# A four-layer graph network on one core: rows gathered in three bf16 parts, two-step maxima, and blocks turned on TensorE

## What was changed

- Before the first aggregation, x is split into three bf16 parts (high, middle, low) by ScalarE and GpSimd and stored as rows of 1,536 bytes instead of 1,024; the first dense stage does the same with its result. `aggregate` gathers these rows, and sums them with three bf16 matmuls into one PSUM bank. Two banks alternate; the second shares a bank with the last count chunk, so the order of the counts changes and two waits are added.
- Gathers in `aggregate` and `attend` are written out for all batches, and take their indices from the full table with constant offsets; the copies of the indices are gone.
- VectorE loads the accumulator places of two pairs at a time.
- In `attend` the scores of a batch are turned as one block of 64 rows (pair and head) by 128 edges. Each row's first and last segment maxima are found, laid out by pair, summed on TensorE to 8 rows of 16, scanned both ways, spread back to 64 rows by TensorE, and used as starts of two scans of 128 over all 64 rows. The masks for this come from longer tables.
- In `neighbour_sums` the transposing DMA is gone: the columns are loaded plainly in blocks of 128 x 128, made f32 by ScalarE, turned by TensorE four at a time into one PSUM bank, and added to the rows by VectorE in seven pieces.

```diff
+            for n in range(5):
+                part = x_parts[:, n % 2, :, :].bitcast(BF16)
+                rest = x_rest[:, n % 2, :, :]
+                pool.wait_ge(high_ready, n + 1)
+                if n >= 2:
+                    pool.wait_ge(low_ready, n - 1)
+                pool.tensor_tensor(rest, x_rows(n), part[:, :, 2 * D:3 * D], ALU.subtract).then_inc(rest_ready, 1)
+                pool.wait_ge(middle_ready, n + 1)
+                pool.tensor_tensor(rest, rest, part[:, :, D:2 * D], ALU.subtract).then_inc(last_rest_ready, 1)
...
+                done(dve.tensor_copy(masks[0:m, c, 1:P], bias_rows[0:m, c, 1:P]))
+                dve.tensor_tensor_scan(to_last[:, ::-1], fresh[:, 1:P + 1][:, ::-1], fresh[:, 1:P + 1][:, ::-1], 0.0,
+                                       ALU.min, ALU.min)
+                done(dve.tensor_tensor_scan(to_first, fresh[:, 0:P], fresh[:, 0:P], 0.0, ALU.min, ALU.min))
...
-        part = t.ps[0][:, 0:cols]
+        def part(j):
+            return t.ps[0][:, 0:cols] if j % 2 == 0 else t.ps[1 + SHARED][:, P:P + cols]
...
         def _(pool):
-            def step(i, slot):
-                if not isinstance(i, int) or i >= SLOTS:
+            for i in range(NBATCH):
+                slot = i % SLOTS
+                if i >= SLOTS:
                     pool.wait_ge(part_done, (i - SLOTS + 1) * G)
-                pool.tensor_copy(t.index[:, slot, :], t.src_i[:, bass.ds(i * G, G)]).then_inc(index_copied, 1)
-                pool.wait_ge(index_copied, i + 1)
-                pool.sem_inc(index_taken, 1)
                 for j in range(G):
-                    pool.indirect_dma_start(t.rows[:, slot, j, 0:width], None, table,
-                                            bass.IndirectOffsetOnAxis(t.index[:, slot, j:j + 1], 0)
+                    k = i * G + j
+                    pool.indirect_dma_start(t.rows[:, slot, j, 0:3 * width // 2], None, table,
+                                            bass.IndirectOffsetOnAxis(t.src_i[:, k:k + 1], 0)
                                             ).then_inc(gathered[slot], 16)
-            over_batches(pool, step)
...
@@ -634,12 +697,23 @@
                     k = i * G + j
                     if j % HG == 0:
                         pe.wait_ge(onehot_ready, 2 * i + j // HG + 1)
-                    if in_loop(i) or k >= 1:
+                    two_back(pe, added, k)
+                    if j == G - 1:
+                        pe.wait_ge(merged, (i + 1) * len(ON_DVE))
+                    parts = t.rows[:, slot, j, :].bitcast(BF16)
+                    sums = part(j)
+                    pe.matmul(sums, onehot[:, j // HG, j % HG, :], parts[:, 2 * width:2 * width + cols],
+                              start=True, stop=False, skip_group_check=True)
+                    pe.matmul(sums[:, 0:width], onehot[:, j // HG, j % HG, :], parts[:, width:2 * width],
+                              start=False, stop=False, skip_group_check=True)
+                    pe.matmul(sums[:, 0:width], onehot[:, j // HG, j % HG, :], parts[:, 0:width],
+                              start=False, stop=True, skip_group_check=True).then_inc(part_done, 1)
+                    if j < 5:
+                        count(i, slot, j)
+                    if j == G - 2:
                         pe.wait_ge(added, k)
-                    pe.matmul(part, onehot[:, j // HG, j % HG, :], t.rows[:, slot, j, 0:cols],
-                              start=True, stop=True, skip_group_check=True).then_inc(part_done, 1)
-                    if j < NC:
-                        count(i, slot, j)
+                        count(i, slot, SHARED)
+                        count(i, slot, 5)
...
-                    if not isinstance(k, int) or k >= 1:
-                        at = place(k - 1)
-                        add(k - 1, at)
+                    if not isinstance(k, int) or k >= 2:
+                        if j % 2 == 0:
+                            at_pair = [place(k - 2), place(k - 1)]
+                        add(k - 2, j, at_pair[j % 2])
...
+                    if j == 7:
+                        merge(i, slot, SHARED)
...
-            pool.wait_ge(mean_ready, NB)
-            pool.memset(t.acc[:, :], 0.0)
+            def step(b, par):
+                if started(b):
+                    pool.wait_ge(mean_ready, b + 1)
+                    pool.memset(t.acc[:, bass.ds(b * W, W)], 0.0)
+                if started(b, 4):
+                    o = b - 4
+                    pool.wait_ge(high_ready, o + 1)
+                    if o >= RING:
+                        pool.wait_ge(low_ready, o - RING + 1)
+                    pool.tensor_tensor(x1_rest[:, o % RING, :], t.x[:, o * D:(o + 1) * D], parts[:, o % RING, 2 * D:3 * D],
+                                       ALU.subtract).then_inc(rest_ready, 1)
...
-                sp.dma_start(fresh[:, slot % 2, 0:G * P],
-                             d.bias[bass.ds(i * G * P, G * P)].partition_broadcast(H)
+                sp.dma_start(masks[:, slot % 2, :], d.masks[bass.ds(i * G, G), :, :].rearrange("k h n -> (k h) n")
+                             ).then_inc(fresh_loaded[slot % 2], 16)
+                sp.dma_start(links[:, slot % 2, 0:2 * G], d.links[bass.ds(i * 2 * G, 2 * G)].partition_broadcast(H)
                              ).then_inc(fresh_loaded[slot % 2], 16)
             over_batches(sp, step)
...
         @block.gpsimd
         def _(pool):
-            def step(i, slot):
-                if in_loop(i) or i >= SLOTS:
+            for i in range(NBATCH):
+                slot = i % SLOTS
+                if i >= SLOTS:
                     pool.wait_ge(part_done, (i - SLOTS + 1) * G)
-                pool.tensor_copy(t.index[:, slot, :], t.src_i[:, bass.ds(i * G, G)]).then_inc(index_copied, 1)
-                pool.wait_ge(index_copied, i + 1)
-                pool.sem_inc(index_taken, 1)
                 for j in range(G):
+                    k = i * G + j
                     pool.indirect_dma_start(t.rows[:, slot, j, :], None, d.kv,
-                                            bass.IndirectOffsetOnAxis(t.index[:, slot, j:j + 1], 0)
+                                            bass.IndirectOffsetOnAxis(t.src_i[:, k:k + 1], 0)
                                             ).then_inc(gathered[slot], 16)
-            over_batches(pool, step)
...
-            def turn_scores(b, par, half):
-                pe.wait_ge(score_ready, b * (G // 2) + (half + 1) * (HG // 2))
-                if in_loop(b) or 2 * b + half >= 1:
-                    pe.wait_ge(run_max_ready, 2 * b + half)
-                for j in range(HG):
-                    col = (half * HG + j) * H
-                    mm = pe.transpose(score_bank[0:H, j * P:(j + 1) * P], scores[:, par, col:col + H], t.ident[:, :])
-                mm.then_inc(score_turned, 1)
+            def turn_scores(b, par):
+                pe.wait_ge(score_ready, (b + 1) * (G // 2))
+                if in_loop(b) or b >= 1:
+                    pe.wait_ge(seg_max_ready, b)
+                pe.sem_inc(waited, 1)
+                pe.transpose(score_rows, scores[:, par, :], t.ident[:, :]).then_inc(score_turned, 1)
+
+            def turn_ends(b):
+                pe.wait_ge(laid_out_ready, b + 1)
+                pe.sem_inc(waited, 1)
+                pe.matmul(end_rows, own_head[:, :], laid_out[:, :, :].rearrange("p j t -> p (j t)"),
+                          start=True, stop=True).then_inc(ends_turned, 1)
+
+            def turn_limits(b):
+                pe.wait_ge(full_ready, b + 1)
+                pe.matmul(limit_rows, head_own[:, :, :].rearrange("p j h -> p (j h)"), full_max[:, :],
...
-                for j in range(G):
-                    mm = pe.transpose(max_cols[:, j * H:(j + 1) * H], seg_max[:, j * P:(j + 1) * P],
-                                      t.ident[0:H, 0:H])
+                mm = pe.transpose(max_cols, seg_max, t.ident[0:GH, 0:GH])
                 if in_loop(b) or b >= 1:
-                    mm = pe.transpose(old_max, run_max[:, 1 - par, G * P - 1:G * P], t.ident[0:H, 0:H])
+                    mm = pe.transpose(old_max, chain_max[:, 1 - par, 2 * G - 1:2 * G], t.ident[0:H, 0:H])
...
                     if j == 2 and has_batch(i - 2):
-                        turn_scores(i - 2, slot % 2, 1)
-                    if j == HG + 2 and has_batch(i - 1):
-                        turn_scores(i - 1, 1 - slot % 2, 0)
+                        turn_scores(i - 2, slot % 2)
+                    if j == 3 and has_batch(i - 2):
+                        turn_ends(i - 2)
                     if j == 4 and has_batch(i - 2):
+                        turn_limits(i - 2)
+                    if j == 5 and has_batch(i - 2):
                         turn_max(i - 2, slot % 2)
...
-            def first_scan(b, par):
-
...
+            def find_ends(b, par):
+
...
+                first, last = masks[:, par, P + 1:2 * P + 1], masks[:, par, 2 * P + 1:ROW]
```

(169 more changed lines are left out.)

169 lines of the change are left out of this document (121 added, 48 removed).

## What the kernel has to compute

```python
x = layernorm(x + L0(x)); x = layernorm(x + L1(x)); x = layernorm(x + L2(x)); x = layernorm(x + L3(x))

# L0: mean over the edges that end at a node
agg = segment_sum(x[src], dst); counts = segment_sum(ones, dst)
relu(where(counts > 0, agg / counts, agg) @ W.T + b)
# L1: the same mean, then
out = mean @ W_l.T + b_l + x @ W_r.T
out = out / norm(out, rows); relu(batchnorm(out) * gamma + beta)
# L2: two attention layers, then relu(h @ w1 + b1) @ w2 + b2
q, k, v = h @ Wq, h @ Wk, h @ Wv              # 8 heads of 32
e = sum(q[dst] * k[src], -1) / sqrt(32)
a = exp(e - segment_max(e, dst)[dst]); alpha = a / (segment_sum(a, dst)[dst] + 1e-9)
h = layer_norm(segment_sum(v[src] * alpha, dst) @ Wo + h, g, b)
# L3: edges in both directions
z = x @ w1.T + b1
out = x @ w0.T + b0;  out[:, 0:128] += segment_sum(z[src], dst) + segment_sum(z[dst], src)
```

## Where the time went without the edit

| | us |
|---|---|
| median of 3 runs | 4216.77 |
| lowest, highest | 4213.64, 4222.16 |
| the profiled execution | 4218.31 |
| its span | 4216.3 |
| PE busy in the span | 3373.9 (80%) |
| DVE busy | 3101.6 (74%) |
| POOL busy | 1859.1 (44%) |
| ACT busy | 1710.1 (41%) |

### Profiler output for the unedited kernel

How to read it: one execution, slowest core, us unless ns; L and a number is a source line. 1 busy time by engine, 2 the same in 40 slices (tenths; PEclk the granted TensorE clock), 3 DMA queues, 4 the chain that set the end, 5 groups by cost and what they waited for, 6 DMA issues and landing times. The chain is left out here.

```text
span 4216.3 us, 77285 instructions
## 1 busy us (share of the span) xinstructions
PE 3373.9 (80%) x15062; PEld 2137.3 (51%) x15063; DVE 3101.6 (74%) x6431; ACT 1710.1 (41%) x4220; POOL 1859.1 (44%) x1890
## 2 busy tenths in 40 slices
PE   3999998688888972887888878688888878769797
PEld 2555554344444451755555555465555545449744
DVE  4777776776666637299999999739999999862366
ACT  0677776366666632333333332133333333223201
POOL 1777775377666500255555553025555555300000
PEclk8999999899999996899889898698888898869999
DMA  1444444244444401355444443044444444300294
GB/s 50 154 152 155 158 157 141 72 154 150 143 143 143 138 26 39 113 140 136 128 134 132 126 137 89 18 130 135 132 129 131 131 132 129 87 25 18 58 286 106
DMA packets 244750, 501.57 MB, mean 119 GB/s; under 512 B 113793, under 2 KB 140630, under 8 KB 244502
## 3 DMA queue, kind: packets, MB, share of 16 engines
q0 software_dynamic: 106496, 330.67, 28.8%
q1 hardware_dynamic: 134496, 165.40, 11.6%
q10 hardware_dynamic: 3510, 3.20, 0.2%
HBM read 368.55 MB, written 110.11 MB: 114 GB/s over the span
## 5 line engine op out<-in xcount | busy, mean ns | idle before, releaser
L1322 POOL DMA_INDIRECT rows<-dram_kv,index x832 | 913.4, 1098 | 319.1 <-issue 234.4
L627 PE MATMUL bank<-src_onehot_a,dst_onehot_a 128*128 128x512 fp8e4 (+1 forms) x3640 | 840.8, 362 | 0.0
L1381 PE MATMUL bank<-rows,edge_node 128*128 128x264 f32 x1664 | 631.9, 467 | 129.0 <-DVE acc L1548 128.2
L639 PE MATMUL bank<-rows,onehot_a 128*128 128x257 f32 (+1 forms) x1664 | 542.6, 408 | 153.6 <-DVE acc L733 127.4
L733 DVE TENSOR_TENSOR acc<-bank,acc 128x257 f32 (+1 forms) x832 | 352.7, 424 | 424.5 <-PE bank L639 384.4
L1345 PE MATMUL bank<-queries,node_edge 128*128 x1664 | 613.1, 456 | 48.5 <-DVE s L1466 12.2
L603 POOL DMA_INDIRECT rows<-in_x,index x416 | 450.6, 1083 | 159.4 <-issue 116.2
L627 PEld LDWEIGHTS bank<-src_onehot_a,dst_onehot_a 128*128 128x128 bf16 x3640 | 348.2, 99 | 339.5 <-issue 21.2
L603 POOL DMA_INDIRECT rows<-dram_x,index x416 | 432.3, 1039 | 159.2 <-issue 116.5
L639 PEld LDWEIGHTS bank<-rows,onehot_a 128*128 128x128 f32 x1664 | 289.6, 193 | 342.7 <-DVE acc L733 242.6
L1345 PEld LDWEIGHTS bank<-queries,node_edge 128*128 128x128 f32 x1664 | 315.7, 218 | 242.9 <-issue 218.4
(11 more groups left out here) (254 smaller groups left out, 4591.2 us busy)
## 6 DMA issues: line engine op xcount, KB each, us to landing
dram_edge_counts<-row_counts SPq DMA_DIRECT2D x104, 800.0 KB
rows<-dram_edge_counts SPq DMA_DIRECT2D x25, 800.0 KB, 4.7
rows<-dram_kv,index POOLq DMA_INDIRECT x832
dram_kv<-kv_out SPq DMA_DIRECT2D x50, 260.0 KB, 2.0
rows<-in_x,index POOLq DMA_INDIRECT x416
rows<-dram_x,index POOLq DMA_INDIRECT x416
dram_x<-x SPq DMA_DIRECT2D x50, 128.0 KB, 1.7
fresh<-dram_segment_bias SPq DMA_DIRECT2D x104, 32.0 KB
```

Source lines behind the costliest of these rows:

```text
L627: mm = pe.matmul(counts(c), dst_onehot[:, ring, n, :], src_onehot[:, ring, n, :].bitcast(F8)[:, edges(c)], start=c in ON_DVE and n == 0, s ...
L639: pe.matmul(part, onehot[:, j // HG, j % HG, :], t.rows[:, slot, j, 0:cols], start=True, stop=True, skip_group_check=True).then_inc(part_d ...
L1322: pool.indirect_dma_start(t.rows[:, slot, j, :], None, d.kv, bass.IndirectOffsetOnAxis(t.index[:, slot, j:j + 1], 0)).then_inc(gathered[sl ...
L1381: pe.matmul(t.ps[3 + j % 2][:, 0:W], onehot[:, slot, j, :], t.rows[:, slot, j, 0:W], start=True, stop=True).then_inc(part_done, 1)
```

## Expected

It took GpSimd's gathers, with TensorE nearly as full, to bound the first aggregation, and VectorE to bound attention. Its terms, -80 - 100 - 240 + 110 + 10 = -300 us, gave 3,920 us, range 3,810 to 4,060.

## Timing with the edit

Run time went up by 6.9%.

The kernel after takes 4511.56 us (median of 4, 4501.84 to 4515.16) against 4218.57 us before: a ratio of 1.069, with a 95% interval of 1.067 to 1.071. It is 7% slower. Its profiled span is 4513.4 us.

A forecast was written before the change was run, and what follows sets the result against it.

The forecast's parts named there:

- Paired loads give a little.: Attention: loading accumulator places two at a time gives a little back, inside the 240 us saved over both layers.
- Two-step maxima, 240 us over both attentions.: Attention, limited by VectorE at 16.4 us a batch: shorter scans save 2.2 us a batch; 240 us in all over both layers.
- Aggregations, 80 and 100 us.: First aggregation falls from 11.9 to 10.4 us a batch, 80 us saved; the second, with longer batches, saves 100 us.
- TensorE's own term: Aggregation: three bf16 matmuls take 0.38 us instead of 0.64 us a pair, so TensorE gives back 2.1 us a batch.
- Gathers of 9.4 us a batch.: First aggregation: written-out gathers on GpSimd without index copies leave about 8 x 1.1 + 0.6 = 9.4 us a batch.
- Neighbour sums, 110 us.: Neighbour sums, TensorE already full: 625 new transposes at 0.15 us add 94 us; with shared-bank waits, 110 us.
- the one shared bank adds waits: Neighbour sums: the single bank shared by the new transposes adds waits, taking the cost from 94 us to 110 us.
- Tables, 10 us.: Table stage before the first aggregation: it gets longer and adds 10 us.
- The way it could end slower.: Round trips keep attention at 16.4 us, adds and wider rows hold aggregations near 12 us: about 4,330 us, chance 0.08 slower.

## Afterwards

### Why the prediction was wrong

The forecast was 3,920 us, 300 us faster; the kernel became 4,512 us, 293 us slower. The main cause is the paired loads of the accumulator places, which were forecast to give a little back, and which turned the gains of the main stages into losses: with single loads put back the changed kernel took 4,300 us instead of 4,512, and with pairs alone put into the kernel before, that kernel took 4,568 us instead of 4,216. The second cause is the neighbour sums, 113 us, which the forecast had. With both undone the kernel took 4,184 us, a ratio of 0.992 (0.990 to 0.994) to the kernel before.

- **"Paired loads give a little."** This is the step that failed: a gain was put down for them with no row behind it, and their own time and its cover were left out. A load of a place into a register of VectorE takes about 0.7 us in which its queue gets nothing new (0.30 us the load, the rest register arithmetic and a check). With one load at a time, the product ahead of it (0.69 us) covers that, and no hole shows. Two in a row take about 1.46 us, the same product covers 0.69, and 0.77 us shows; it shows four times a batch in attention (idle time there 4.1 us a batch instead of 1.0). With four in a row the holes were 2.2 to 2.8 us. There are as many loads as before; what was lost is the cover. The profile before could have warned: asked for the line of the loads (L1562), it shows them with 0.30 us each. And VectorE was busy 94% of attention with eight loads a batch in it, so each must have been hidden by the instruction beside it, and a pair would have to find a second one.

- **Two-step maxima, 240 us over both attentions.** The work was priced well: VectorE's busy time fell from 15.4 to 13.4 us a batch, against 2.2 us forecast. The stage became 48 and 52 us longer all the same because of the pairs, and with single loads it was only 29 and 24 us shorter than before, not 120. Part of what is missing shows ahead of the score sums, 108 us of "issue" over both attentions: single loads that now follow short steps, each waiting for the one ahead of it. In the second attention VectorE also stopped at eight turns of its loop then, for 3.3 to 3.9 us. The sum counted busy time that was removed and took it for time; the steps that replaced a long scan also took away the cover of the loads behind them. Moving those loads was not tried.

- **Aggregations, 80 and 100 us.** They became 17 and 29 us longer. With single loads the second fell by 61 us. The first did not, because VectorE now stopped for about 5.3 us at each turn of its loop, 53 us in all, which it had not done there before. With the loop written out as well, the two took 589 and 586 us, 50 and 103 us less than before the change. So a gain was there, and VectorE's instruction stream held it back; the forecast had read the stage by GpSimd and TensorE alone, and left VectorE's loop and loads out. Not all of the 103 us is the change's: the kernel before lost 36 us to such stops in its second aggregation, and it was not run with its loop written out. TensorE's own term was too large as well: it was to give back 2.1 us a batch in the first aggregation, and its busy time fell from 10.9 to 10.1 us.

- **"Gathers of 9.4 us a batch."** The index copies went, but the 0.3 us between two gathers stayed when they were written out (91.4 us in 299 gaps after the change). With everything else out of the way GpSimd set the pace at 11.2 us a batch, not 9.4.

- **Neighbour sums, 110 us.** Right: 113 us. TensorE was full before the change, so 625 transposes at 0.165 us had to be added to its time. That the one shared bank adds waits was not seen: TensorE's idle time there was under 10 us in 200.

- **Tables, 10 us.** They cost 23 us, and the first dense stage another 12, which was not counted. Both stages now make the three parts of their rows, by turns of ScalarE and GpSimd, but in the table stage that had ended 42 us before the first gather. VectorE's work set the time: it rose from 41.9 to 63.5 us, in part new mask work, in part old instructions that took longer while GpSimd subtracted (the same four took 7.04 us instead of 2.34). That the subtractions slow them is read from the times alone; no run took the two apart. What set the first dense stage stays open.

- **The way it could end slower.** The forecast put 8% on a slower kernel, at about 4,330 us, by round trips between TensorE and VectorE and by wider rows. The result was beyond even that time, and not for these reasons: with the round trips, the shared bank and the wider rows all kept, and only the loads and the sums undone, the kernel was 0.8% faster than before.

### What to carry to other kernels

An engine that is busy nearly all of a stage hides its register loads behind the instruction in flight; count what stands beside each load before moving it. Loads in a row are served one after another, so bring them to places with a long instruction queued ahead rather than together. An idle time put to "issue" is worth a look at what stands in the program just there: a load or the jump of a loop is missing from the timeline, and asking the profile for its line shows when it ran and for how long. Where TensorE is full, work moved to it is paid in full, whatever engine or queue it relieves.

### What the runs showed of the hardware that was not expected

A loop of VectorE may stop at each turn, or not. The first aggregation had no such stop in the kernel before, nor in the changed kernel, but ten of 4.7 to 5.6 us once its loads were single. The second had ten of 3.4 to 4.1 us before the change, ten of 5.5 to 5.9 us after it, and none in the kernel before with paired loads. Writing the loop out took 71 us from each of the two stages of the kernel with single loads, of which the stops were 53 and 52 us. It looks as if the place of the loop in the program decides; no run moved a loop and changed nothing else.

The stops come with transfers of instructions. The profile has a DMA queue of the kind "instruction" (q14); its packets, MB and share from 120 to 770 us, with single loads and in the changed kernel, which had no stop there:

```profile
q14 instruction: 63, 0.52, 0.2%
```

```profile
q14 instruction: 13, 0.11, 0.0%
```

In the second aggregation it moved 62 packets in the kernel before, which stopped, and 11 in the kernel before with paired loads, which did not. Two packets lie within one such stop, from 266.9 to 272.5 us with single loads. VectorE's sequencer did nothing there for 4 us behind the jump; at the turns of an aggregation without a stop that was about 0.2 us. In the attentions it pauses for 2.7 to 3.9 us behind each jump but the last, in the kernel before as in the changed one; their loops were not written out.

The Trainium skill, "Runtime: NRT & Kernel Launch", section "Instruction fetch mechanics", says that a jump to instructions outside the part held in the engine's instruction memory makes it wait for them to be fetched, and names this as a reason to unroll. That the stops went with the jump agrees, and so do these packets; how much of a stop is the fetch itself, no run here shows.

VectorE's instructions took longer while GpSimd subtracted: in the table stage one mask scan of 128x128 took 2.84 us beside a subtraction, and the next of the same kind, with GpSimd idle, 0.42 us.
